# ScalarE does its pieces of the last and the next tile one block step later, right behind its copy of the transposed rows

**Trace summary.** How to read it: one execution, slowest core, us unless ns; L and a number is a source line. 1 busy time by engine, 2 the same in 40 slices (tenths; PEclk the granted TensorE clock), 3 DMA queues, 4 the chain that set the end, 5 groups by cost and what they waited for, 6 DMA issues and landing times. The chain is left out here.

```text
span 4687.5 us, 75237 instructions
## 1 busy us (share of the span) xinstructions
PE 4046.4 (86%) x20890; PEld 3020.8 (64%) x20890; DVE 3371.0 (72%) x8843; ACT 1881.8 (40%) x4065; POOL 3148.5 (67%) x3640
## 2 busy tenths in 40 slices
PE   4688888888888898888888898888866999999998
PEld 2566565656566565666666565656545888888887
DVE  2577777877777787877777787877745577677767
ACT  3244544535354444535444453535322233333322
POOL 1676776766776767676767676676737676777662
PEclk7698998988999999999988999998968999999999
DMA  4222222232323232323222222232313233333322
GB/s 170 88 83 84 90 81 93 78 98 76 99 80 96 78 96 78 95 81 90 86 95 80 86 87 85 89 96 82 93 51 142 86 117 121 107 121 116 121 90 86
DMA packets 187142, 441.74 MB, mean 94 GB/s; under 512 B 84072, under 2 KB 92648, under 8 KB 176368
## 3 DMA queue, kind: packets, MB, share of 16 engines
q1 hardware_dynamic: 180592, 420.40, 28.0%
q0 software_dynamic: 6144, 16.79, 1.1%
HBM read 394.15 MB, written 42.99 MB: 93 GB/s over the span
## 5 line engine op out<-in xcount | busy, mean ns | idle before, releaser
L642 PE MATMUL bank<-wo,ident 128*128 128x256 f32 x2398 | 758.7, 436 | 33.0 <-DVE XQ L850 33.0
L1445 DVE TENSOR_TENSOR e_hs<-e_g,e_hs 128x512 fp32r<-128x512 f32 x248 | 504.3, 2034 | 170.4 <-ACT e_hs L1329 170.4
L642 PEld LDWEIGHTS bank<-wo,ident 128*128 128x128 f32 x2398 | 478.3, 217 | 145.2 <-DVE XQ L850 51.4
L291 POOL TENSOR_TENSOR R<-R 128x128 f32<-128x128 f32 x128 | 83.9, 656 | 678.0 <-ACT R L426 678.0
L1206 POOL TENSOR_TENSOR e_w<-e_raw,e_one 128x2048 fp32r<-128x2048 f32 x75 | 295.2, 3936 | 255.4 <-PE dn L1286 247.6
L922 DVE SCALAR_TENSOR_TENSOR acc<-bank,taps,acc 128x256 f32<-128x256 f32 x768 | 369.8, 481 | 119.1 <-ACT acc L462 97.5
L457 ACT COPY uT<-bank 128x256 f32<-128x256 f32 x512 | 189.8, 371 | 639.8 <-PE bank L628 639.6
L628 PE MATMUL bank<-ident,UF 128*128 128x128 f32 x1024 | 237.0, 317 | 236.7 <-DVE UF L897 231.6
L1267 PE MATMUL up<-e_xs,e_w 128*128 128x512 f32 x992 | 394.5, 398 | 13.5 <-issue 11.7
L1329 ACT CAST e_hs<-e_g 128x512 fp32r<-128x512 f32 x248 | 154.0, 621 | 625.9 <-DVE e_g L1443 625.9
L628 PEld LDWEIGHTS bank<-ident,UF 128*128 128x128 f32 x1024 | 129.6, 156 | 410.5 <-DVE UF L897 294.3
(11 more groups left out here) (221 smaller groups left out, 10805.6 us busy)
## 6 DMA issues: line engine op xcount, KB each, us to landing
Gk<-gram_d SPq DMA_DIRECT2D x128, 1024.0 KB, 6.8
Gq<-gram_d SPq DMA_DIRECT2D x128, 1024.0 KB, 8.9
e_raw<-in_w SPq DMA_DIRECT2D x75, 1024.0 KB, 4.9
e_xr<-xg_d SPq DMA_DIRECT2D x23, 512.0 KB, 5.7
yg_d<-e_ys SPq DMA_DIRECT2D x23, 512.0 KB, 6.5
xg_d<-PN SPq DMA_DIRECT2D x15, 768.0 KB, 10.1
xT<-in_xT SPq DMA_DIRECT2D x17, 256.0 KB, 5.9
xt<-in_x SPq DMA_DIRECT2D x16, 256.0 KB, 6.3
```

The costliest lines, as they stand in the source:

```text
L642: mm(bank[1][:, 256:512], ident[:, :], wo[:, 0, :], start=True, stop=True)
L1445: tt(hs[:, f % 3, 1, :], g[:, f % 2, :], hs[:, f % 3, 0, :].bitcast(F32), ALU.subtract).then_inc(lo_in, 1)
```

**Timings so far.**

- median of 3 runs: 4688.21 us (4686.55 to 4692.6)
- profiled execution, own time: 4689.3 us
- its span: 4687.5 us
- TensorE matmul busy: 4046.4 us (86%)
- VectorE busy: 3371.0 us (72%)
- ScalarE busy: 1881.8 us (40%)
- GpSimd busy: 3148.5 us (67%)
- from 200 to 3300 us (attention): TensorE, VectorE, ScalarE, GpSimd busy: 2692.04, 2364.23, 1418.30, 2169.77 us

**Computes.**

```python
q = silu(conv(x @ Wq.T)); k = silu(conv(x @ Wk.T)) * scale; v = silu(conv(x @ Wv.T))   # causal, 4 taps
a = sigmoid(x @ Wa.T + ba); beta = sigmoid(x @ Wb.T + bb)
def step(S, ins):
    q_t, k_t, v_t, a_t, b_t = ins
    read = einsum('bhk,bhkv->bhv', k_t, S)
    err = read - v_t
    S = a_t[:, :, None, :] * S - b_t[:, :, None, None] * k_t[..., None] * err[:, :, None, :]
    return S, einsum('bhk,bhkv->bhv', q_t, S)
o = layernorm(o, per head) * sigmoid(x @ Wg.T)
y = o @ Wo.T
```

**Change tried.** ScalarE's calls of `post_slot` and `pre_slot` move from the end of a slot to the place right behind the copy of the transposed rows, and take the argument `s - 2` instead of `s - 1`. In `pre_slot` the order becomes last tap, silu, key, forget gate. The two square roots (at 4 and 15) are taken out of `post_slot` into `post_root`, which stays at the end of the slot with `s - 1`. The other engines are as they were.

```diff
             def pre_slot(u, par, s):
                 if s == 17:
                     betas(u)
-                if s in (19, 21, 23, 25):
-                    forget(u, par, s - 19)
-                    forget(u, par, s - 18)
+                if 13 <= s < 29:
+                    last_tap(u, s - 13)
                 if 14 <= s < 30:
                     silu(u, par, s - 14)
                 if 19 <= s < 23:
                     key(u, par, s - 15)
-                if 13 <= s < 29:
-                    last_tap(u, s - 13)
+                if s in (19, 21, 23, 25):
+                    forget(u, par, s - 19)
+                    forget(u, par, s - 18)
...
+            def post_root(u, s):
+                if s == 4:
+                    act.wait_ge(var_ps, u * H + H + 2)
+                    act.activation(rstd_rows[:, :], pc[0:H, 0:TT], ACT.Sqrt, bias=eps[0:H, :]).then_inc(sd_in, 1)
+                else:
+                    act.wait_ge(ln_step, u * 6 + 2)
+                    act.activation(stat[:, :, 8:9], stat[:, :, 7:8], ACT.Sqrt, bias=eps[:, :]).then_inc(ln_root, 1)
+
             def post_slot(u, par, s):
...
-                if s == 4:
-                    act.wait_ge(var_ps, u * H + H + 2)
-                    act.activation(rstd_rows[:, :], pc[0:H, 0:TT], ACT.Sqrt, bias=eps[0:H, :]).then_inc(sd_in, 1)
...
-                if s == 15:
-                    act.wait_ge(ln_step, u * 6 + 2)
-                    act.activation(stat[:, :, 8:9], stat[:, :, 7:8], ACT.Sqrt, bias=eps[:, :]).then_inc(ln_root, 1)
...
             def body(tile, par, pre, post):
                 for st, n1, n2, i, s in slots_of(tile, par, pre):
                     rows(st, i)
+                    if post:
+                        post_slot(tile - 1, 1 - par, s - 2)
+                    if pre:
+                        pre_slot(tile + 1, 1 - par, s - 2)
                     if i == 0:
...
                     if i == 2 and n1:
                         key_rows(n1)
-                    if post:
-                        post_slot(tile - 1, 1 - par, s - 1)
-                    if pre:
-                        pre_slot(tile + 1, 1 - par, s - 1)
+                    if post and s - 1 in (4, 15):
+                        post_root(tile - 1, s - 1)
...
             for s in range(20):
+                if s in (4, 15):
+                    post_root(NT - 1, s)
                 post_slot(NT - 1, 1, s)
```

**Predicted.** The prediction took attention's serial block round trips as the bound, VectorE busiest and losing time to late ScalarE copies. From 4688 us it took 50 and 25 and added 30: 4643 us, range 4595 to 4700.

**Effect.** The kernel now needs 0.98% more time.

The changed kernel takes 4734.39 us (median of 3 runs, 4729.44 to 4741.42) against 4688.21 us before: ratio 1.0098, 95% interval 1.0078 to 1.0117. It is slower by 46 us, 1%, and clear of the noise. The time forecast was 4643 us.

The account below looks back on a forecast made before the run.

Parts of the forecast that it names:

- the sum: Whole kernel: 4688 us before, minus 50 and 25 us of waits, plus 30 us for later taps, gives 4643 us.
- way to be slower: Attention: VectorE pays the tap delay in all eight blocks, TensorE sets the pace; 54 lost against 30 gained, 4712 us.
- The uT copies start sooner, worth 50 us, and 25 us more from convolutions and state updates: Attention blocks: ScalarE's other pieces fill its idle time, so transposed-row copies start about 1 to 2 us sooner in some blocks.
- The tap behind the copy costs 30 us: First two blocks of a step: last convolution tap follows the uT copy, 0.45 us each, 54 us at most, 30 counted.
- The later forget table costs GpSimd only idle time: Attention: the table of forget gates comes later for GpSimd, which was to lose only idle time; priced at nothing.

**Why the prediction was wrong.**

The forecast was 4643 us, with 4595 to 4700 us as the range and 0.68 for faster. The kernel took 4734 us, 46 us more than the 4688 us of before.

In this part a slot is the time from the end of VectorE's solve of one block to the end of the next, numbered 0 to 31 in a tile by the solve that ends it. Unread matmuls are those that TensorE does and whose results nobody reads. Sums by tile are of tiles 1 to 14, from one trace each.

- **Main cause: TensorE's clock.** In the new order TensorE is at 1.2 GHz for 623 us in tiles 1 to 14, where it was 504 us; the mean granted clock there falls from 0.914 to 0.895. Nine more unread matmuls a tile, put where TensorE waits, raise it to 0.928 and take the changed kernel from 4734 to 4663 us, while its ScalarE order and the new waits stay as they are. The same matmuls in the kernel before take only 9 us off, to 4680 us. So the new order isn't slower by itself: it is slower where it lets the clock fall. The cleanest piece lies behind the last solve: there TensorE has 17.07 us more at 1.2 GHz in one stretch, and the rest of the kernel takes 9 us longer; the three edited kernels without that stretch don't have the 9 us. Run by run the time of a kernel goes with its mean clock, about 3 us for each 0.001; between the mean clocks of the two kernels, 0.912 and 0.898, that is 42 to 46 us, an estimate.
- **The step that failed: the sum took every instruction's length as fixed.** It only moved waits: 75 us of waits for TensorE gone, 30 us for ScalarE added. It put the clock at nothing, and VectorE's own instructions too. Its way to be slower came nearest in its words, that TensorE sets the pace where the copy comes sooner, but it priced that at fixed lengths too, as 24 us lost. VectorE's time in tiles 1 to 14 shows what came in place of the sum ("fed" is with the nine matmuls more):

| us in tiles 1 to 14 | before | changed | changed, fed | before, fed |
|---|---|---|---|---|
| whole | 2930.8 | 2966.6 | 2907.7 | 2908.1 |
| VectorE busy | 2240.4 | 2281.5 | 2275.9 | 2243.8 |
| idle until TensorE | 476.6 | 424.2 | 371.9 | 452.5 |
| idle until ScalarE | 35.4 | 77.4 | 78.4 | 34.6 |
| other idle time | 178.4 | 183.5 | 181.5 | 177.2 |

The waits for TensorE fell by 52 us and not by 75, those for ScalarE rose by 42 us and not by 30, and VectorE is busy 41 us longer, which the sum had at nothing. Of the 59 us by which the nine matmuls shorten the changed kernel here, 52 are VectorE's waits for TensorE: that is the part that the low clock had eaten. With the nine matmuls in both orders, the new one has 81 us less of waits for TensorE, but 44 us more of waits for ScalarE and 32 us more of VectorE's own work, and comes out even in these tiles. So the loss of 46 us goes with the clock, and that the 45 us of gain don't come even with the clock raised lies in the longer instructions and in the waits for ScalarE.

- **"The uT copies start sooner, worth 50 us, and 25 us more from convolutions and state updates": right as waits.** From 200 to 3300 us the solve's start waits 42 us less and the state update 33 us less. But VectorE's wait for TensorE's transposes grew by 12 us there (293.2 against 281.4 us). With the pieces of the last tile alone moved, the shortest of the 14 instances of each slot add up to 2.9 us less a tile than before. That kernel still took 4701 us, at a clock of 0.90.
- **"The tap behind the copy costs 30 us": right for the convolution, and short by its neighbour.** The convolution's wait for the tap rose from 20.8 to 48.4 us, 28 us. Not counted was the product of the silu with beta, which now waits for a silu that starts later, behind a table load (12.9 us for the values, 4.4 us for the keys). Slots 25 and 29 are 0.77 us longer each.
- **"The later forget table costs GpSimd only idle time": wrong.** GpSimd did have the idle time, but its chain slid under other VectorE instructions. In slot 18 the two TENSOR_SCALARs of the layer norm took 0.92 and 1.40 us instead of 0.56 and 0.60 us, and the gates' SCALAR_TENSOR_TENSORs 82 us in 14 tiles instead of 69. Both together are 29 us of VectorE's time in 14 tiles (16 and 13). With the forget table's copy moved ahead in that one slot the kernel took 4673 us; 13 us of those 62 are the slot's own. That GpSimd's later chain also lengthened the gates' instructions is read from what ran beside them; no run tests it alone. The sum's step that failed here is its price of nothing for this term.
- **The pieces do not add up one by one.** With the next tile's pieces put back it took 4701 us (12 us above before), with the last tile's put back 4712 us (23 us above), and with both moved 46 us above. By the shortest instance of each slot, the whole change costs 0.55 us a tile, 8 us of the 36 us by which tiles 1 to 14 grew; in a second trace of the same changed kernel it costs nothing (0.09 us less than before). The other 28 us are slots that are sometimes longer, and those are mostly the slots where the clock falls.

Still open: why the clock falls in just these slots. In the changed kernel TensorE was busy 5.44 of the 6.00 us from 2705 to 2711 us and all of the 1.30 us behind them, at full clock, and then fell; from 2694 to 2700 us, in the same place of the kernel before, it was busy 5.19 of 6.00 us, and no fall followed. Also not shown is how much of the 71 us is the clock's and how much comes from TensorE's work lying elsewhere, and whether a filling chosen for the old order would bring it as much.

**What to carry to other kernels.**

Where unread matmuls hold TensorE's clock, their places are tuned to one order of the other engines. Move another engine's work, and read the granted clock slot by slot before judging the move; then judge it once more with the filling set anew. Here that turned 46 us lost into 25 us won against the kernel before, and 17 us against the kernel before with the same filling, which wasn't chosen for it. And when an engine off the path starts later, look at what it will then run beside: its own idle time is not the only price.

**What the runs showed of the hardware.**

**TensorE's clock has a large lever on a chain of round trips.** The same four matmuls of 128x256 took 1.13 us at full clock and 2.08 us at half. Where TensorE was on the path for the whole of a low stretch, behind the last solve, 17.07 us at 1.2 GHz went with 9 us more time, about half. Over tiles 1 to 14 less of it shows: 119 us more at 1.2 GHz went with 36 us more time (the change), and 207 us less with 59 us less (the changed kernel with nine more unread matmuls a tile), but these pairs differ in other things too. Between the kernel before and the same with these matmuls it is 118 us less with 23 us less, and with the last tile's pieces alone moved 90 us more with 1 us more.

The Trainium skill, "TensorE: Matmul & The Clock Gate", section "Part 1: The HAM clock gate", gives two levels, 1.2 and 2.4 GHz, and puts the lower one down to an idle TensorE. The two levels agree with this trace (every fall is to 0.50). The idleness fits in part: ahead of the 117 falls in tiles 1 to 14 of the changed kernel TensorE was busy 78% of 6 us in the median, against 88% over the attention stage. It doesn't fit the fall at 2712.3 us: there TensorE had been busy 92% of the 7.3 us before, and had not stood idle for more than 0.82 us at a time since the clock rose at 2698.7 us.

**How long a VectorE instruction takes depends on which GpSimd instruction runs beside it.** A TENSOR_SCALAR of 128x256 took 0.41 us with nothing beside it, 0.56 to 0.74 us beside GpSimd's short multiplies and copies (L322 to L329), and 1.40 us beside its 128x512 multiply (L317). The gates' SCALAR_TENSOR_TENSOR took 0.485 us alone and beside GpSimd's short 128x72 multiplies (L305), 0.60 or 0.87 us beside its 128x288 multiplies (L314), and 1.1 to 1.5 us beside its sums (L346, L348). GpSimd's 128x512 multiply didn't get longer by it: 1.33 us before and 1.32 us changed, in the median. GpSimd at that time in the changed kernel:

```profile
1915.51 1.70 POOL L314 TENSOR_TENSOR Wd<-Gk,R 128x288 f32<-128x288 f32 x2
1917.17 1.37 POOL L317 TENSOR_TENSOR Wx<-Gk,R 128x512 f32<-128x512 f32 x1
```

and VectorE's pair beside it:

```profile
1916.44 2.25 DVE L977 TENSOR_SCALAR xt<-xt,stat 128x256 f32<-128x256 f32 x2
```

The Trainium skill, "GPSIMD Engine Reference", section "1. Specifications", says that GpSimd's SBUF interfaces are shared with VectorE, with contention for VectorE's instructions that have two SBUF inputs or a 2-port mode. The trace agrees for SCALAR_TENSOR_TENSOR, which has more than one SBUF input: 0.865 us beside GpSimd's 128x288 multiply in the changed kernel, in the median, against 0.485 us alone. TENSOR_SCALAR, with one SBUF tensor as input, grew as well (1.40 us against 0.41 us); whether it runs in a 2-port mode no run here shows.
